# The head of a two-layer interaction tower regrouped: both tiles' one-hot rows ahead of the look-ups, late selections inside the first step's pairs, W1 in two loads

**Profile.** How to read it: one execution, slowest core, us unless ns; L and a number is a source line. 1 busy time by engine, 2 the same in 40 slices (tenths; PEclk the granted TensorE clock), 3 DMA queues, 4 the chain that set the end, 5 groups by cost and what they waited for, 6 DMA issues and landing times.

```text
span 230.3 us, 5249 instructions
## 1 busy us (share of the span) xinstructions
PE 216.4 (94%) x2164; PEld 202.9 (88%) x2164; DVE 124.4 (54%) x231; ACT 49.2 (21%) x112; POOL 115.0 (50%) x122
## 2 busy tenths in 40 slices
PE   3495989999999999999999999999999999999996
PEld 2393966999989999999999999999999999999895
DVE  6689857787172346676323567663235668630001
ACT  0007123023213601212136012121360112122002
POOL 5777777777777777777777777720000000000000
PEclk9997697999999999999999999999999999999999
DMA  6599105745001265455012655540015554300000
GB/s 186 151 310 434 40 6 161 211 134 150 7 6 11 49 187 183 128 157 177 6 10 49 188 180 164 161 133 0 3 49 179 185 156 154 119 3 0 0 3 0
DMA packets 16555, 25.52 MB, mean 111 GB/s; under 512 B 4269, under 2 KB 6818, under 8 KB 16404
## 3 DMA queue, kind: packets, MB, share of 16 engines
q1 hardware_dynamic: 11658, 20.99, 28.1%
q0 software_dynamic: 3648, 0.94, 4.5%
q10 hardware_dynamic: 1226, 3.26, 4.4%
HBM read 7.20 MB, written 0.00 MB: 31 GB/s over the span
## 4 chain that ended last, share of the span: by engine, by line
PE 87%; DVE 5%; DMA 4%; issue 2%; ACT 1%; ACTq 0%; DVEq 0%
PE layer_bank L990 40%; PE tower_bank L1055 16%; PE gram_bank L1034 7%; PE gram_bank L900 4%; DMA image_sb<-image 4%; PE gram_bank L973 2%; PE tower_bank L1121 2%; PE layer_bank L931 2%; DVE chosen L691 1%; DVE pairs L735 1%; PE turn_bank L1012 1%; PE tower_bank L1068 1%; PE tower_bank L1067 1%; PE gram_bank L951 1%; PE layer_bank L973 1%
## 5 line engine op out<-in xcount | busy, mean ns | idle before, releaser
L432 POOL DMA_INDIRECT x<-tbl,idx x114 | 114.1, 1001 | 35.9 <-issue 34.4
L990 PE MATMUL layer_bank<-w_t,pairs 117*128 117x128 f32 x840 | 100.7, 278 | 0.3
L990 PEld LDWEIGHTS layer_bank<-w_t,pairs 117*128 117x128 f32 x840 | 96.2, 192 | 2.5 <-DVE pairs L735 0.9
L735 DVE TENSOR_TENSOR pairs<-stacks 117x512 f32<-117x512 f32 x90 | 58.0, 688 | 13.8 <-DMA stacks<-x_turned 11.9
L1055 PE MATMUL tower_bank<-lookup_space,w_t 128*128 128x128 f32 x312 | 35.8, 274 | 0.0
L1055 PEld LDWEIGHTS tower_bank<-lookup_space,w_t 128*128 128x128 f32 x312 | 35.1, 189 | 0.3
L746 DVE COPY lookup_space<-gram_bank 128x320 f32<-128x320 f32 x32 | 14.2, 486 | 24.5 <-PE gram_bank L1034 23.1
L735 DVE TENSOR_TENSOR pairs<-x_turned,stacks 117x512 f32<-117x512 f32 x15 | 10.4, 693 | 17.5 <-DMA stacks<-x_turned 16.6
L526 ACT ACTIVATE h_rows<-layer_bank 128x512 f32<-128x512 f32 x15 | 9.0, 597 | 49.9 <-PE layer_bank L990 49.9
L537 ACT ACTIVATE lookup_space<-gram_bank 128x320 f32<-128x320 f32 x32 | 12.2, 435 | 30.0 <-PE gram_bank L1034 27.4
L1034 PE MATMUL gram_bank<-x_diag,h_rows 32*128 32x80 f32 x512 | 18.1, 278 | 0.0
(11 more groups left out here) (112 smaller groups left out, 156.7 us busy)
## 6 DMA issues: line engine op xcount, KB each, us to landing
stacks<-x_turned SPq DMA_DIRECT2D x38, 234.0 KB
stacks<-x_turned SPq DMA_DIRECT2D x90, 78.0 KB
w_t<-w SPq DMA_DIRECT2D x1, 2496.0 KB, 12.6
x<-tbl,idx POOLq DMA_INDIRECT x114
stacks<-x_turned ACTq DMA_DIRECT2D x7, 234.0 KB
image_sb<-image ACTq DMA_DIRECT2D x1, 880.0 KB, 8.2
image_sb<-image ACTq DMA_DIRECT2D x1, 640.0 KB, 5.0
wt_sb<-wt SPq DMA_DIRECT2D x1, 512.0 KB, 5.6
```

Of the source, the lines that this page charges most:

```text
L432: nc.gpsimd.indirect_dma_start(out=x2[:, t % 2, f * DIM:(f + 1) * DIM], out_offset=None, in_=tables[f], in_offset=bass.IndirectOffsetOnAxi ...
L735: nc.vector.tensor_tensor(pairs[0:rows, pair_slot(s, n), :], plain_stack(plain, s, slice(0, rows)), other, ALU.mult).then_inc(pair_formed, 1)
L990: last = nc.tensor.matmul(L[s % 2][:, g * P:(g + 1) * P], pairs[0:rows, pair_slot(s, n), g * P:(g + 1) * P], w0_t[0:rows, n, :], start=(n ...
```

**Timings so far.**

| | before |
|---|---|
| time, median of 3 runs | 230.47 us (230.37 to 231.93) |
| the profiled execution's own time | 232.16 us |
| its span in the profile | 230.3 us |
| PE busy | 216.4 us (94%) |
| PE weight loads busy | 202.9 us (88%) |
| DVE busy | 124.4 us (54%) |
| ACT busy | 49.2 us (21%) |
| POOL busy | 115.0 us (50%) |
| mean granted PE clock | 0.978 |

**Reference program.**

```python
# ids (512, 39): row numbers into 39 tables of 1,000 to 125,000 rows of 16 floats; dense_ctx (512, 16)
e = jnp.stack([tbl_f[ids[:, f]] for f in range(39)], axis=1)         # (512, 39, 16)
x0 = h = e
outs = []
for W in (W0, W1):                                                   # (128, 39*39, 1), (128, 39*128, 1)
    Wr = W[:, :, 0].reshape(128, 39, h.shape[1])
    h = jnp.einsum('bfd,bqd,hfq->bhd', x0, h, Wr)
    outs.append(h)
z = jnp.sum(jnp.concatenate(outs, axis=1), axis=2)                   # (512, 256)
h = jnp.concatenate([z, dense_ctx], axis=1)                          # (512, 272)
h = jnp.maximum(h @ W_top1 + b_top1, 0.0)                            # 512 wide
h = jnp.maximum(h @ W_top2 + b_top2, 0.0)                            # 256 wide
y = h @ W_top3
```

**Patch.** DVE makes five of tile 1's six one-hot groups right behind tile 0's six, before the first look-up; PE issues the spreads in the same order. ACT takes over the small copies of the identity and of `own` from DVE. Five of tile 1's look-ups, not three, are made before the transposes, and the last two between the transposes and the picks. Their selections come on DVE as follows: four before the fields are repeated, the fifth after the transposed rows are kept, the last two after the first and second pair tile of step 0; `first_step` waits for all of them, as its banks are theirs. The sum of the two halves of W0 moves behind the repeat of the fields. The dense layer waits for the one-hot rows and no longer for selections, and uses other banks. 20 filler transposes in two places become 10 filler matmuls in one. W1 is loaded in two parts, the second only when tile 0's gathers have landed. One transfer of step 1's stacks goes from ACT's queue to SP's.

```diff
@@ -113,14 +113,19 @@
-LOOK_EARLY = 3
-LOOK_MORE = (3, 4, 5)
-LOOK_LAST = (2, 2, 6)
-SELECT_LATE = {(1, 6): (3, 4), (2, 6): (5,), (3, 0): (6,)}
-WARM = (12, 8)
-PLAIN_ACT = {1: (3,), 2: (1, 2, 3), 3: (1, 2, 3)}
+LOOK_EARLY = 5
+SELECT_EARLY = 4
+SELECT_LATE = {0: 5, 1: 6}
+SPREAD_EARLY = 5
+WARM = 10
+PLAIN_ACT = {2: (1, 2, 3), 3: (1, 2, 3)}
+W1_EARLY = 20
...
@@ -204,7 +209,7 @@
...
         SIDE = (L[0], T, G[0], G[1])
-        DENSE_BANKS = (L[1], G[3], T, Z)
+        DENSE_BANKS = (L[0], L[1], T, Z)
...
@@ -235,7 +240,7 @@
...
         ident_doubled = sem("ident_doubled")
-        fan_picked = sem("fan_picked")
+        picks_made = sem("picks_made")
...
@@ -273,6 +278,7 @@
...
         DENSE_LOADS = 2 * TILES_R
+        W1_LOADS = 2
...
@@ -280,8 +286,7 @@
         def lookup_bank(t, l):
-            late = {3: G[2], 4: G[3], 5: Z, 6: Z}
-            return late[l] if t and l >= LOOK_EARLY else G[(NL * t + l) % 4]
+            return G[(NL * t + l) % 4]
...
@@ -379,7 +384,9 @@
...
             sp.dma_start(wt1_z[:], wt1[0:2 * HID, :].rearrange("(k p) n -> p k n", p=P)).then_inc(small_in, 16)
-            sp.dma_start(w1_t[:], w1).then_inc(w1_in, 16)
+            sp.dma_start(w1_t[:, 0:W1_EARLY, :], w1[:, 0:W1_EARLY, :]).then_inc(w1_in, 16)
+            sp.wait_ge(x_landed[0], 16 * LARGE)
+            sp.dma_start(w1_t[:, W1_EARLY:FIELDS, :], w1[:, W1_EARLY:FIELDS, :]).then_inc(w1_in, 16)
...
@@ -441,6 +448,37 @@
...
             act.dma_start(image_sb[:, IMAGE8:IMAGE], image[:, IMAGE8:IMAGE]).then_inc(image_in, 16)
+            def make_picks():
+                act.wait_ge(ident_done, 1)
+                for i in range(2):
+                    nc.scalar.activation(ident_twice[:, i * FIELDS:(i + 1) * FIELDS], ident[0:FIELDS, 0:FIELDS], ACT.Copy
+                                         ).then_inc(ident_doubled, 1)
+                act.wait_ge(ident_doubled, 2)
+                for fan in range(len(FANS)):
+                    first = ident_twice[:, FANS[fan]:FANS[fan] + 1]
+                    window = bass.AP(tensor=first.tensor, offset=first.offset,
+                                     ap=[list(first.ap[0]), [1, BLOCKS], [1, FIELDS]])
+                    nc.scalar.activation(fan_pick[:, fan, :].rearrange("p (j f) -> p j f", f=FIELDS), window, ACT.Copy
+                                         ).then_inc(picks_made, 1)
+                for plain in range(1, len(PLAIN)):
+                    first = ident_twice[:, PLAIN[plain]:PLAIN[plain] + 1]
+                    window = bass.AP(tensor=first.tensor, offset=first.offset,
+                                     ap=[list(first.ap[0]), [0, BLOCKS], [1, FIELDS]])
+                    nc.scalar.activation(plain_pick[:, plain - 1, :].rearrange("p (j f) -> p j f", f=FIELDS), window,
+                                         ACT.Copy).then_inc(picks_made, 1)
+            def make_ones():
+                act.wait_ge(own_done, 1)
+                for slot in range(2):
+                    for b in range(SHARE):
+                        nc.scalar.activation(x_diag[:, slot, :, FIELDS, b],
+                                             own[:, b:b + 1].to_broadcast([P, CHUNKS * GROUPS]), ACT.Copy
+                                             ).then_inc(ones_done, 1)
...
@@ -587,6 +625,8 @@
...
                 nc.scalar.activation(y_sb[0:1, t * P:(t + 1) * P], y_bank(t), ACT.Copy).then_inc(y_kept, 1)
+            make_picks()
+            make_ones()
...
@@ -595,7 +635,6 @@
...
                 keep_plain(plain)
-            make_plains(1)
...
@@ -788,38 +827,23 @@
...
                 mark_rows(0, i)
-            dve.wait_ge(own_done, 1)
-            for slot in range(2):
-                for b in range(SHARE):
-                    nc.vector.tensor_copy(x_diag[:, slot, :, FIELDS, b],
-                                          own[:, b:b + 1].to_broadcast([P, CHUNKS * GROUPS])).then_inc(ones_done, 1)
-            for i in range(2):
-                nc.vector.tensor_copy(ident_twice[:, i * FIELDS:(i + 1) * FIELDS], ident[0:FIELDS, 0:FIELDS]
-                                      ).then_inc(ident_doubled, 1)
-            dve.wait_ge(ident_doubled, 2)
-            for fan in range(len(FANS)):
-                first = ident_twice[:, FANS[fan]:FANS[fan] + 1]
-                window = bass.AP(tensor=first.tensor, offset=first.offset,
-                                 ap=[list(first.ap[0]), [1, BLOCKS], [1, FIELDS]])
-                nc.vector.tensor_copy(fan_pick[:, fan, :].rearrange("p (j f) -> p j f", f=FIELDS), window
-                                      ).then_inc(fan_picked, 1)
-            for plain in range(1, len(PLAIN)):
-                first = ident_twice[:, PLAIN[plain]:PLAIN[plain] + 1]
-                window = bass.AP(tensor=first.tensor, offset=first.offset,
-                                 ap=[list(first.ap[0]), [0, BLOCKS], [1, FIELDS]])
-                nc.vector.tensor_copy(plain_pick[:, plain - 1, :].rearrange("p (j f) -> p j f", f=FIELDS), window
-                                      ).then_inc(fan_picked, 1)
-            for l in range(NL):
+            for i in range(SPREAD_EARLY):
+                mark_rows(1, i)
+            for l in range(2):
                 select(0, l)
-            for i in range(NS):
+            for i in range(SPREAD_EARLY, NS):
                 mark_rows(1, i)
+            for l in range(2, NL):
+                select(0, l)
+            for l in range(SELECT_EARLY):
+                select(1, l)
+            repeat_fields(0)
...
             nc.vector.tensor_tensor(w0_t[0:ROWS, :, :], w0_a, w0_b, ALU.add).then_inc(w0_kept, 1)
-            for l in range(LOOK_EARLY):
-                select(1, l)
-            repeat_fields(0)
...
                 keep_turned(0, r)
+            for l in range(SELECT_EARLY, LOOK_EARLY):
+                select(1, l)
...
@@ -831,8 +855,8 @@
...
                         form_pairs(s, n)
-                    for l in SELECT_LATE.get((s, n), ()):
-                        select(1, l)
+                    if s == 0 and n in SELECT_LATE:
+                        select(1, SELECT_LATE[n])
...
@@ -863,9 +887,6 @@
...
                     pe.wait_ge(onehot_done, at - 1)
-                if (t, i) == (1, 1):
-                    pe.wait_ge(dense_kept, 1)
...
@@ -879,19 +900,7 @@
...
                     pe.wait_ge(image_in, 16 * IMAGE_LOADS)
-                if t and l in (3, 4):
-                    pe.wait_ge(plain_kept, len(PLAIN) - 1)
-                elif t and l == 5:
-                    pe.wait_ge(pair_formed, FAN0_PAIRS)
-                elif t and l == 6:
-                    pe.wait_ge(selected, at)
-                elif at == NL:
-                    pe.wait_ge(dense_kept, 2)
-                elif at >= 4:
+                if at >= 4:
...
@@ -935,7 +944,7 @@
                 if fan == 0:
-                    pe.wait_ge(fan_picked, MADE)
+                    pe.wait_ge(picks_made, MADE)
...
@@ -945,7 +954,13 @@
             def pick_plain(plain):
-                if plain == len(PLAIN) - 1:
+                if plain == 1:
+                    pe.wait_ge(selected, NL + 4)
+                elif plain == 2:
+                    pe.wait_ge(selected, NL + LOOK_EARLY)
+                else:
...
@@ -956,7 +971,7 @@
                 pe.wait_ge(dense_in, 16 * DENSE_LOADS)
-                pe.wait_ge(selected, 4)
+                pe.wait_ge(onehot_done, NS * LOOK_TILES)
...
@@ -966,6 +981,8 @@
                 pe.wait_ge(w0_kept, 1)
+                pe.wait_ge(selected, NL * LOOK_TILES)
...
@@ -1023,7 +1040,7 @@
...
                     pe.wait_ge(ones_done, 2 * SHARE)
-                    pe.wait_ge(selected, NL + LOOK_MORE[1] + 1)
+                    pe.wait_ge(plain_kept, len(PLAIN) - 1)
...
@@ -1039,7 +1056,7 @@
...
                 if t == 0:
-                    pe.wait_ge(w1_in, 16)
+                    pe.wait_ge(w1_in, 16 * W1_LOADS)
...
@@ -1132,24 +1149,27 @@
...
                 spread(0, i)
-            for l in range(NL):
+            for i in range(SPREAD_EARLY):
+                spread(1, i)
+            for l in range(2):
+                look_up(0, l)
+            for i in range(SPREAD_EARLY, NS):
+                spread(1, i)
+            for l in range(2, NL):
...
             dense_layer()
-            for i in range(NS):
-                spread(1, i)
...
                 look_up(1, l)
-            pe.wait_ge(onehot_done, NS * LOOK_TILES)
             pe.wait_ge(ident_done, 1)
-            for _ in range(WARM[0]):
-                nc.tensor.transpose(L[1][:, 0:P], ident[:], ident[:])
+            pe.wait_ge(dense_kept, 2)
+            for _ in range(WARM):
+                nc.tensor.matmul(L[1][:, 0:P], ident[:], ident[:], start=True, stop=True)
...
                 turn_x(0, r)
-            pe.wait_ge(selected, NL + LOOK_EARLY)
-            for _ in range(WARM[1]):
-                nc.tensor.transpose(G[3][:, 0:P], ident[:], ident[:])
+            for l in range(LOOK_EARLY, NL):
```

(5 more changed lines are left out.)

**Effect.** The kernel now needs 2.7% less time.

| | before | after |
|---|---|---|
| time, median of 4 runs | 230.83 us (230.37 to 231.93) | 224.98 us (223.97 to 233.5) |
| ratio to before, 95% interval | | 0.9725 (0.9663 to 0.9787) |
| the profiled execution's own time | 232.16 us | 225.46 us |
| its span | 230.3 us | 223.6 us |
| PE busy | 216.4 us (94%) | 214.6 us (96%) |

The change makes the kernel about 2.7% faster: some 6.3 us by the ratio, 5.9 us between the two medians. All ratios leave out executions that ran over 1.5% above the fastest of their kernel at a lower mean clock: here the one of 233.5 us (mean clock 0.971), which the median of 224.98 us still counts. The profiled execution of the kernel before was 1.3 us longer than that kernel's median, so differences between traces come out somewhat larger than the ratio.

A forecast was written before the change was run, and what follows sets the result against it. PE, nearly without gaps from step 1 on, was taken as the bound, so time off its head comes off the end: 1.0 + 2.44 + 0.56 + 0.3 = 4.3 us, less 0.4 us, giving 226.6 us, between 224.4 and 229.2.

The forecast's parts named there:

- The path that the one-hot rows leave: Head before step 1: tile 1's one-hot rows, 3.92 us of DVE, leave the path; early selections done by about 26 us.
- The gathers as the new limit at 28.24 us: Before the transposes: ACT got tile 0's gathers at 28.24 us, so transposes start at about 28.8 us, 1.5 us earlier.
- Step 0 about 1 us earlier: Step 0's start: waits for the last selection at about 36.9 us, near the picks' end; starts about 1 us earlier.
- Look-ups off PE's path: Look-ups of 1.63 and 0.81 us between steps 0 and 1, and 0.56 us in step 2, go.
- The gaps caused by late selections, put at 0.3 us: Small gaps in PE that the late selections caused, worth some 0.3 us.
- 0.4 us off for pairs that come too late: Step 1: its pairs may come just behind PE, which now arrives earlier; 0.4 us taken off the gain.
- The sum: Whole kernel: 1.0 + 2.44 + 0.56 + 0.3 = 4.3 us of gain, with 0.4 us taken off it.
- The clock: Open term: 0.76 around step 0's start before; the low level may fall on transposes and picks after PE waits some 2 us.
- The strongest rival that I had named: Transposes, late look-ups and picks at half clock: 8 us more, less 1.7 us, about 233 us; slower by over 1%: 0.05.

**Why the prediction was right, and where its terms were not.**

The forecast was 226.6 us, between 224.4 and 229.2; the kernel takes 224.98 us. The direction and the mechanism were right, two terms of the sum were too small, and one assumption was wrong.

The main cause of the gain is that TensorE (PE), which bounds the kernel from its first steps on, gets to its first full step 5.07 us earlier (43.22 us, not 48.29), and then loses 1.84 us less before the second layer of the first tile; together 6.9 us of the span, of which 0.2 us is given back later. Two parts of the change make it, and a run tells them apart: the shorter way to the transposes of the first tile, and the place of four late look-ups. With the last four look-ups of tile 1 put back between and into the first steps, and enough filler matmuls to keep PE busy, the kernel took 228.94 us, 0.9872 of the kernel before. So the rest of the change, above all the earlier one-hot rows, is worth some 3.0 us (1.3 to 4.6 us by the interval of 0.9872) when PE is kept busy up to the transposes, and the placing of the four look-ups some 3.9 us by the traces (3.4 us by the two ratios, 0.9725 / 0.9872, uncertain by some 2 us).

What held the transposes before was DVE's own queue. From 20.70 us to the end of its early selections at 29.86 us it was idle for only 0.59 us, so PE's low clock there can have cost no more than that. The change took 3.6 of the 3.9 us of one-hot rows and the 1.13 us of W0's sum out of this queue. Which share of the 3.0 us each of them has, no run shows, since none put back W0's sum, or ACT's small copies, alone.

- **The path that the one-hot rows leave.** I said that tile 1's one-hot rows, 3.9 us of VectorE (DVE), would be made while the image loads, and that the path through the selections would become shorter by them. Right as a mechanism: with them put back the kernel was as slow as before (ratio 1.0014). That run also moved the dense layer and lowered the clock, so it gives no clean size. I left out that W0's sum, 1.13 us, leaves the same path.
- **The gathers as the new limit at 28.24 us.** I took the landing of tile 0's gathers from the profile of before as fixed, so the transposes could win only 1.5 us. This step failed. The chain after does go back to the gathers, but they land at about 26.7 us and the transposes start at 27.20 us, 3.08 us earlier. I then thought that the split load of W1 had made room for them; that was wrong too. With W1 in one load again the gathers landed at 26.6 us and the kernel took 225.39 us, and in the kernel before with the split alone they landed at 26.9 us and nothing was won (ratio 0.9994). The 28.24 us is one execution's reading of a transfer that the kernel before did not depend on. GpSimd (POOL) issued the last of these gathers at about the same time, so it is the landing that was late, some 3.7 us behind the start of the issue and not 2.3; why is open. The last issue for this tile in the kernel before, which started at 24.38 us in the changed one:

```profile
24.54 0.94 POOL L432 DMA_INDIRECT x<-tbl,idx  x1 [0.30 <-issue]
```

- **Step 0 about 1 us earlier.** The term was too small: it is 2.48 us earlier (35.39, not 37.87 us). I had step 0 wait for the last selection at 36.9 us. That selection ended at 35.16 us, before PE was through with the picks, so the 3.08 us of the transposes came through, less 0.6 us for the longer work behind them.
- **Look-ups off PE's path.** The 2.44 us between steps 0 and 1 and the 0.56 us in step 2 are gone, as forecast.
- **The gaps caused by late selections, put at 0.3 us.** The term was mis-sized: the same work of PE takes 1.28 us less besides the look-up. I read the 0.33 us of idle time that PE shows between 60 and 70 us. The chain of waits runs through DVE's selection and pairs for over 5 us there, since DVE had waited 5.17 us for the look-up in step 2, and PE's weight loads then waited 0.9 us for the late pairs.
- **0.4 us off for pairs that come too late.** Not needed: in the changed kernel PE runs from step 1 to tile 0's second layer without a wait.
- **The sum.** The terms came to 3.9 us where the traces show 6.7 us of span, because step 0 and the gaps were put too low and the 0.4 us was taken off for nothing; no error went the other way. The time still lies in the range, near its lower end.
- **The clock.** I named it as the open term and left it out of the sum. The mean granted clock rose from 0.978 to 0.992, as the stretch at 1.2 GHz from 20 to 27.5 us is gone. Before, PE had stood idle for 2.06 us ahead of it, waiting for ACT's part of the dense layer behind a table load of 1.28 us; now ACT loads its table at 2.24 us, and PE is busy almost without a wait from 15 to 22.5 us. With the four look-ups put back and only the change's 10 fillers, PE was idle for 3.16 us ahead of the transposes, the clock was 0.56 on them and 0.50 again from 35 us, and the kernel was no faster than before (ratio 0.9985). With more fillers it was: step 1 came 3.0 us earlier in the trace. The Trainium skill, in "TensorE: Matmul & The Clock Gate", section "HAM oscillation — how this bites in real kernels", describes batches of matmuls that start at the low clock since PE waited for a transfer ahead of them; the 3.16 us wait for the gathers and the clock of 0.56 behind it agree with that. I had forecast some 2 us of such a wait in the changed kernel; its look-ups and fillers leave only 0.63 us, and its transposes run at the full clock.

The strongest rival that I had named, that transposes, late look-ups and picks all run at half clock and the kernel slows to 233 us, did not happen. Without any fillers the transposes and the late look-ups behind them do run at the low clock, and the kernel still took only 226.37 us, since step 0 then ran at the full one.

**What to carry to other kernels.**

Where two limits meet at one point (here transfers and a vector engine's queue), find which ends last, since making the other earlier wins nothing; and do not take the time of the other from one profile in which nothing depended on it. When work is taken from an engine whose clock falls with idleness, look at what stands there instead; two look-ups more ahead of the transposes did useful work and, together with the fillers, kept the clock up on them. Work that can go anywhere is best put into waits that exist already, as the two look-ups behind the transposes, and not between steps that the busiest engine runs back to back.

**What the runs showed of the hardware.**

- PE's clock also falls with PE busy throughout. In the changed kernel PE works without a gap from 27.2 us on, and it has 0.50 from 35 to 37.5 us, at the end of the picks (matmuls of 39 rows, with PE's weight loads busy only 1.99 of the 5 us from 30 to 35 us). Two other executions of the same kernel had a mean clock of 1.000, so no such stretch, and took 223.97 and 224.5 us against 225.46. Without fillers the low stretch lay on the transposes instead and was not repeated at step 0. What decides this is open.
- Splitting a load of 2.5 MB so that its second half waits for the gathers changed nothing (0.9693 of the kernel before in one load, 0.9725 in two, intervals 0.963 to 0.9755 and 0.9663 to 0.9787). The Trainium skill, in "Perfetto Trace Analysis", section "DMA Optimizations", says that splitting transfers may let the whole finish sooner when the DMA engines are mostly idle. Here they were busy, with a DMA share of 0.90 to 1.03 from 12.5 to 22.5 us in the run with one load, the gathers were not held up by it, and no run shows a gain.
- GpSimd's issue of one gather takes 0.94 us with 0.30 us before the next, so 18 gathers take 22 us to issue, in the kernel before and in the changed one alike (last issue at 24.54 and 24.38 us). In the changed kernel this sets the start of the transposes.
